# Keeping 36 instead of 32 steps of the intermediate image on the chip

**Profiler page.** The page is one execution under the profiler, slowest core; times in us unless marked ns, Lnnn a source line. Parts: engine busy times, 40 slices in busy tenths (PEclk is TensorE's granted clock), DMA queues, the critical chain, the costliest instruction groups (busy, mean ns, idle before and its releaser), DMA issues.

```text
span 3042.8 us, 112915 instructions
## 1 busy us (share of the span) xinstructions
PE 2767.5 (91%) x50080; PEld 1719.7 (57%) x50080; DVE 2671.8 (88%) x3640; ACT 2308.7 (76%) x2098; POOL 866.6 (28%) x2364
## 2 busy tenths in 40 slices
PE   0577899999999999999999999999999999999998
PEld 0233565656565575545655565555655557779766
DVE  8999999998999889988999989999899988777653
ACT  0356677887787877877888778878788778888787
POOL 0111223224332333223332233322332233332332
PEclk9999999999999999999999999999999999999999
DMA  9899699999999999999999999999999999879768
GB/s 392 336 414 350 208 347 413 366 389 349 399 403 384 365 351 416 381 390 340 381 416 373 398 336 394 412 369 373 356 411 392 384 355 326 307 252 307 273 257 335
DMA packets 301401, 1095.43 MB, mean 360 GB/s; under 512 B 34160, under 2 KB 34416, under 8 KB 300912
## 3 DMA queue, kind: packets, MB, share of 16 engines
q1 hardware_dynamic: 187904, 680.09, 60.8%
q0 software_dynamic: 112000, 407.42, 33.1%
q10 hardware_dynamic: 1008, 0.69, 0.1%
HBM read 680.70 MB, written 407.37 MB: 358 GB/s over the span
## 4 chain that ended last, share of the span: by engine, by line
DMA 34%; PE 33%; DVE 23%; ACT 5%; POOL 2%; issue 2%; SPq 0%; ACTq 0%; DVEq 0%; POOLq 0%
PE conv L534 32%; DMA ins<-x 31%; DVE split L773 10%; DVE x_moments L608 6%; DVE y_moments L785 4%; ACT split L428 4%; POOL ins L827 2%; DMA y<-outs 1%; DMA ins<-y 1%; ACT outs L461 1%; DMA y_cache<-x_rows 1%; DVE mv_y L629 1%; DVE mv_x L623 0%; SPq L354 0%; PE stat L506 0%
## 5 line engine op out<-in xcount | busy, mean ns | idle before, releaser
L534 PE MATMUL conv<-split,w_high 64*64 64x512 f16 x32768 | 2244.5, 380 | 139.3 <-POOL split L842 76.7
L534 PEld LDWEIGHTS conv<-split,w_high 64*64 64x64 f16 x32768 | 1120.5, 107 | 840.9 <-issue 124.3
L534 PE MATMUL conv<-split,w_low 64*64 64x512 f16 x16384 | 1300.4, 378 | 0.0
L428 ACT ACTIVATE split<-ins,factor 128x1026 f16<-128x1026 f32 (+1 forms) x784 | 896.1, 1144 | 474.1 <-POOL ins L827 400.9
L773 DVE SCALAR_TENSOR_TENSOR split<-ins,factor,split 128x1026 f16<-128x1026 f32 (+1 forms) x784 | 1001.1, 1279 | 264.0 <-ACT split L428 250.9
L461 ACT ACTIVATE outs<-conv,shift,undo 128x1024 f32<-128x1024 f32 x760 | 910.7, 1198 | 165.5 <-PE conv L534 142.8
L534 PEld LDWEIGHTS conv<-split,w_low 64*64 64x64 f16 x16384 | 577.7, 107 | 327.3 <-issue 7.0
L608 DVE BATCH_NORM_STATS2 x_moments<-y_cache 128x6 f32<-128x512 f32 x940 | 595.2, 680 | 8.1 <-DMA y_cache<-x_rows 7.8
L827 POOL TENSOR_TENSOR ins<-ins,pads 128x4 f32<-128x4 f32 x520 | 210.0, 404 | 1135.7 <-DMA ins<-x 1058.5
L857 POOL DMA_DIRECT2D out<-outs x512 | 289.3, 565 | 600.6 <-ACT outs L461 583.1
L773 DVE SCALAR_TENSOR_TENSOR split<-y_cache,factor,split 128x1024 f16<-128x1024 f32 x256 | 324.7, 1271 | 41.0 <-ACT split L428 41.0
(11 more groups left out here) (70 smaller groups left out, 312.1 us busy)
## 6 DMA issues: line engine op xcount, KB each, us to landing
ins<-x SPq DMA_DIRECT2D x520, 513.0 KB, 7.5
out<-outs POOLq DMA_DIRECT2D x512, 512.0 KB, 7.2
y_cache<-x_rows SPq DMA_DIRECT2D x470, 512.0 KB, 9.4
y<-outs POOLq DMA_DIRECT2D x256, 512.0 KB, 7.9
ins<-y SPq DMA_DIRECT2D x256, 512.0 KB, 6.6
ins<-x_rows SPq DMA_DIRECT2D x42, 512.0 KB, 6.9
y_end<-y_cache POOLq DMA_DIRECT2D x8, 512.0 KB, 6.8
ins<-y_end SPq DMA_DIRECT2D x8, 256.0 KB, 5.4
```

Of the source, the lines that this page charges most:

```text
L428: nc.scalar.activation(half_of(l, b, g, 0), source(l, b, g), ACT.Identity, scale=factor[:, l, b % 2:b % 2 + 1]).then_inc(high_done[l], 1)
L534: last = pe.matmul(conv[lane * HALF:(lane + 1) * HALF, n % 2, h, :], weights[l][ks, b % 2, of, dg, dn, :], split[ks, slot, half, lane, dn: ...
```

**Old kernel.**

- time, median of 3: 3040.13 us (3039.94 to 3044.93)
- the profiled execution's own time: 3044.61 us
- its span: 3042.8 us
- TensorE busy: 2767.5 us (91%)
- VectorE busy: 2671.8 us (88%)
- ScalarE busy: 2308.7 us (76%)
- GpSimd busy: 866.6 us (28%)
- read, written: 680.70 MB, 407.37 MB, 358 GB/s over the span
- chain that ended last: DMA 34%, TensorE 33%, VectorE 23%, ScalarE 5%

**Reference program.**

```python
def _gn(v, G=4, eps=1e-5):
    B_, C_, H_, W_ = v.shape
    g = v.reshape(B_, G, C_ // G, H_, W_)
    m = jnp.mean(g, axis=(2, 3, 4), keepdims=True)
    s = jnp.var(g, axis=(2, 3, 4), keepdims=True)
    return ((g - m) / jnp.sqrt(s + eps)).reshape(v.shape)

x = x + _L0_conv_ref(_gn(x), L0_conv_weight, L0_conv_bias)   # 3x3, padding 1; called y below
x = x + _L1_conv_ref(_gn(x), L1_conv_weight, L1_conv_bias)
```

**Modification.**

`CACHED` goes from 32 to 36, so 28 instead of 32 steps of y are stored and loaded again. The room for the 4 added slots of 4 KB a partition comes from the space that is set aside for the descriptors of GpSimd's transfers, now 1024 bytes a partition. The share of chunks of a pair of tasks is weighted 1.5 where y is neither stored nor loaded (17 of 50 pairs) and 1.15 elsewhere; before, the weights were equal in effect, as no pair met the condition. The spans of the cache that receive chunks are set anew. The side column of a split is written by a function of its own, for the task three ahead instead of two.

```diff
-CACHED = 32
+CACHED = 36
+SCRATCH = 1024
...
-        room = [0.2 if T - 1 - p <= seam and p + HEAD < seam else 1.2 for p in range(T - HEAD - 4)]
+        room = [1.15 if T - 1 - p <= seam or p + HEAD < seam else 1.5 for p in range(T - HEAD - 4)]
...
-        for first, end, i in ((5, 18, 0), (18, 33, 12), (33, 49, CACHED - RING)):
+        for first, end, i in ((5, 18, 0), (18, 30, 12), (30, 38, 20), (38, 50, CACHED - RING)):
...
-            def take_rim(k):
+            def side(k):
 
                 if k.step == T - 1:
                     pool.wait_ge(params_ready[1], k.image + 1)
                 for g in new_groups(k):
+                    slot = half_at[1, k.image, g] % SPLITS
+                    pool.wait_ge(high_done[1], place(1, k.image, g) + 1)
+                    nc.gpsimd.tensor_copy(split[:, slot, :, :, 0], pad_split[:, k.image % 2, :, :]).then_inc(sided, 1)
+
+            def take_rim(k):
+
+                for g in new_groups(k):
                     at, slot = place(1, k.image, g), half_at[1, k.image, g] % SPLITS
-                    pool.wait_ge(high_done[1], at + 1)
-                    nc.gpsimd.tensor_copy(split[:, slot, :, :, 0], pad_split[:, k.image % 2, :, :]).then_inc(sided, 1)
                     pool.wait_ge(low_done[1], at + 1)
...
                 store(n, k)
                 if n + 2 < len(tasks) and tasks[n + 2].layer == 1:
                     take_rim(tasks[n + 2])
+                if n + LOOK < len(tasks) and tasks[n + LOOK].layer == 1:
+                    side(tasks[n + LOOK])
                 if n + LOOK + 1 < len(tasks) and tasks[n + LOOK + 1].layer == 0:
                     pad(tasks[n + LOOK + 1])
...
-    nc = bacc.Bacc("TRN2", target_bir_lowering=False, num_devices=1)
+    nc = bacc.Bacc("TRN2", target_bir_lowering=False, num_devices=1, dynamic_dma_scratch_size=SCRATCH)
```

**Effect.** The edit saved 1.5% of the run time.

| | before | after |
|---|---|---|
| time, median | 3040.03 us (3033.36 to 3044.93, 4 runs) | 2993.22 us (2990.94 to 2997.22, 4 runs) |
| ratio | | 0.9849, 95% interval 0.9827 to 0.9871 |
| the profiled execution's own time, its span | 3044.61, 3042.8 us | 2997.22, 2995.2 us |
| TensorE, VectorE busy | 2767.5, 2671.8 us | 2753.5, 2669.9 us |
| moved | 1095.43 MB | 1061.85 MB, 33.6 less |

A forecast was written before the change was run, and what follows sets the result against it. The prediction took full DMA transfers (share 1.00 at 382 GB/s) as the bound in the long middle, TensorE close behind. It summed 3040 - 35 - 10 + 3 to about 2998 us, range 2970 to 3032, faster 0.8.

The forecast's parts named there:

- Fewer transfers: Over about 2300 us of full transfers, 64 fewer transfers of y let TensorE do some 1.5% more matmuls: 35 us gained.
- the 88 us of transfer time: Time of the 64 removed transfers, 33.5 MB at 382 GB/s; not all can come back, since TensorE becomes the limit first.
- The side column one task earlier: Aims at 76.7 us in which TensorE waits for GpSimd; counted as 10 us gained.
- Most will pass to the next operand: Of TensorE's 76.7 us of waits for GpSimd, most turn into waits for another operand, so only 10 us count.
- The uneven chunks: VectorE's work rises in the 17 middle pairs of an image and falls to 5.50 us in outer pairs; 3 us lost.
- 5.97 us a pair: VectorE's predicted work in each of an image's 17 middle pairs, with 1.51 chunks, against 5.66 with 1.28 chunks.
- the rival of 3077 us: Outer pairs gain nothing, waiting for the same 4 load buffers; 17 fuller pairs of 7 images lose 37 us; slower: 0.1.
- The small descriptor space: Could hold back stores, but GpSimd issues only a few at a time; given little weight, no term in the sum.

**Why the prediction was right, and which of its steps failed.**

The forecast was 2998 us (2970 to 3032), and the kernel took 2993.22. The largest cause is the one that the forecast named: 64 transfers of 512 KB less, in stretches where the 16 DMA engines were full (share 1.00 at 382 GB/s). It is shown by putting transfers back: with 64 copies of 512 KB from memory to memory added to the changed kernel, for which nobody waits, the time rose to 3020.93 us, 26 of the 47 us lost (0.84% of the time before). With the chunks (the pieces of x that are read for its moments) spread evenly over the pairs the same copies cost 18 us. So about half of the gain, 18 to 26 us, is the transfers' own part. That is an estimate: the copies load memory at both ends, but their packets are fewer, and took 45 to 61 us of the 16 engines' time where the change had removed 72. That the removal pays where transfers are full shows in the seventh image, which has no chunks to read: it lost its 8 transfers too and took 341.8 us before and 340.9 after, with TensorE busy in all of 150 us looked at.

The parts of the sum, one by one:

- **Fewer transfers, forecast 35 us.** Mis-sized: 18 to 26 us by the copies. The 35 us were the room that TensorE was taken to have, from 1.5% more matmuls in a stretch (2360 to 2700 us) read as free of chunks for much of it. But that stretch reads chunks until about 2480 us. Behind them TensorE did 2778 matmuls in 150 us, 18.5 a us against 17.5 in the full stretches, 6% more: it stood further behind the transfers than forecast. What kept the gain below the 88 us of transfer time is where the transfers fell away. Of the 64, 16 belong to the first, the seventh and the last stretch, where hardly anything came back. The other 48, 8 an image, fell away in the 17 middle pairs of an image, those that now neither store nor load y. These took 92 us before, and 89 after with VectorE busy in 88.74 us and TensorE in 88.58 of them, so they can hardly get shorter. The pairs around them stay full of transfers (share 1.01). The six images with chunks did gain 37.5 us in the traces, and in a full stretch of 340 us TensorE did 1.8% more, but that holds the gain of the weights too, which I had not seen.
- **The side column one task earlier, forecast 10 us.** This step failed. The side column written early, alone in the kernel before, gave a ratio of 1.0003 (0.9987 to 1.0018), and the changed kernel without it is as fast as with it (0.9838 against 0.9849). TensorE's 76.7 us of waiting for that column turned into 80.0 us more of waiting for ScalarE's evacuation. "Most will pass to the next operand" should have been "all": here the wait for the last operand to arrive had no cost of its own.
- **The uneven chunks, forecast as a cost of 3 us.** This step failed in its sign. The change weights the chunks 1.5 in the 17 middle pairs and 1.15 in the others. With even weights the changed kernel took 3010.55 us, so the weights gain 0.52%, 16 us. The sum had only a cost for the pairs that get more chunks, and no gain for those that get fewer. I had priced VectorE in the 17 fuller pairs at 5.97 us a pair by adding the mean durations of its instructions. They took 89 / 17 = 5.24 us, less than before the change (92 / 17 = 5.41). Successive instructions of VectorE overlap: a mean of 1.27 us for a split stands beside starts 1.19 us apart, as the timeline of the changed kernel shows here (start, us, engine, line):

```profile
1586.39 1.27 DVE L774 SCALAR_TENSOR_TENSOR split<-ins,factor,split 128x1026 f16<-128x1026 f32 x1
1587.58 1.28 DVE L786 BATCH_NORM_STATS2 y_moments<-y_cache 128x6 f32<-128x512 f32 x2
1588.78 1.27 DVE L774 SCALAR_TENSOR_TENSOR split<-y_cache,factor,split 128x1024 f16<-128x1024 f32 x1
1589.96 1.28 DVE L609 BATCH_NORM_STATS2 x_moments<-y_cache 128x6 f32<-128x512 f32 x2
1591.16 1.27 DVE L774 SCALAR_TENSOR_TENSOR split<-ins,factor,split 128x1026 f16<-128x1026 f32 x1
```

  At 1.19 us from start to start the 4.51 such items of a fuller pair (two splits, one step of y, 1.51 chunks) come to about 5.4 us, near what it took. So the middle had room for more chunks, and the first 18 pairs of an image, at 400 GB/s, paid for each that stayed (mean of images 2 to 6: 100.4 us with even weights, 97.9 with the change's; 99.8 before the change). The 19 pairs behind the middle did not gain by the weights (105.2 and 106.2 us). For the same reason the rival of 3077 us, in which the outer pairs gain nothing and the fuller ones pay 0.31 us each, did not come: the 0.31 us were not there, and the first 18 pairs did gain. (Its 37 us were also counted over 7 images; chunks are read beside the pairs of 6, which makes 32.) The weights hang on the wider middle: set alone in the kernel before, where 9 instead of 17 pairs are free of y, they gave 1.0014 (1.0000 to 1.0028).
- **The small descriptor space, not counted, only feared.** Set alone in the kernel before it gave 0.9977 (0.9965 to 0.9990), 7 us. In the traces the end of the program, from the last issue of a transfer to the end of the span, takes 8.9 us with the default space and 3.5 us with 1024 bytes; the whole stretch after the last image's moments went from 208.7 to 200.6 us by the change, and to 200.2 us by the small space alone. The fear of stores held back is not borne out: a store of y lands in 7.9 us before and 7.8 after. On "SBUF — State Buffer" (section "SBUF size: 192, 224, or 256?") the Trainium skill counts 16 KiB a partition off for this space; here 1024 bytes were enough, and no run tells where it becomes too little.

So the sum came out near the truth by luck, as errors met: 9 to 17 us too many for the transfers and 10 for the side column, against 19 for the weights and 7 for the descriptor space that were missing. The parts as measured: transfers 18 under even weights, weights 16, descriptor space 7, side column 0, which leaves 5 of 46 us. With even weights and the copies put back the kernel kept 0.41% (0.23 to 0.60%), and the descriptor space explains 0.23% (0.10 to 0.35%). Whether the rest is a part of its own, such as the freed load buffers or the new spans of the cache, which were not tried alone, or transfer time that the copies do not stand for, or noise, stays open: the intervals overlap.

**What to carry to other kernels.**

When a stretch is full of transfers, shifting them in time to a stretch with room can be worth nearly as much as removing some, and removing some is what widens that stretch; do both together: here the shift alone, without the transfers removed, brought nothing (ratio 1.0014). Price an engine by starts in the timeline, not by the mean duration of one instruction (1.19 against 1.27 us here); a group's busy time over its count shows only the overlap within the group. To learn what an engine has left, take a stretch that is wholly free of the limit, not one that still holds a third of it. A long total of waits for one operand promises little by itself: ask which operand would come next.

**What the runs showed of the hardware that was not expected.**

In this kernel the end of the program depends on the space set aside for the descriptors of GpSimd's transfers: 8.9 to 9.0 us after the last issue with the default, 3.4 to 3.5 us with 1024 bytes a partition, seen in three kernels with the first and six with the second. It counts in the measured time, which fell by 7 us (3 to 11) from that alone.
